# Reloading the sorted token rows of a mixture-of-experts layer: two DMA transfers per batch (1 and 14 tiles) in place of four (1, 3, 4 and 7)

## The chip, the cores and the metric

The kernel runs on one core of one Trainium2 chip. The metric is the device time of one execution in microseconds (us), as the median over runs. The core has five engines that matter here: TensorE (PE, its weight loads PEld), VectorE (DVE), ScalarE (ACT), GpSimd (POOL), and SyncE (SP), which issues nearly all plain DMA transfers.

## The reference, cut to what matters

A two-layer decoder on x of shape (4, 512, 128), four batches of 512 tokens. Layer 0 has neighbourhood attention, an additive cross attention that ends in a gate, and a mixture of eight experts of which each token takes two. Layer 1 has attention over the 32 largest scores, a cross attention, and another mixture. The change lies in the first mixture:

```
x = hidden_states.reshape(-1, H)
probs = softmax(x @ gate_w.T)
w, idx = top_k(probs, 2);  w = w / sum(w)
combine = zeros((T, E)).at[arange(T)[:, None], idx].add(w)
for each expert e:
    g, u = split(x @ gate_up[e].T, 2)
    out += combine[:, e, None] * (silu(g) * u @ down[e].T)
```

## The kernel before, in words

The mixture is computed sparsely. For each batch, VectorE ranks the eight logits of a token and gives each of its two copies a slot in a list that is sorted by expert, in which every expert begins at a multiple of 128. 2*512 copies and the padding fit in NT = 15 tiles of 128 rows (line 50). GpSimd writes the copies to their slots in a DRAM tensor `x_rows` with eight indirect DMAs of 64 KB (`scatter`, L1743, L1754). SyncE reads the sorted rows back into `x_tiles` (`load_rows`, L632, L642). Tile i is 128 tokens of one expert.

TensorE goes through the tiles in half steps, the words `t`, `g` and `u` of a sequence that is written out by hand (`half`, L863). Step n = -1 turns tile 0 (`turn_x`, L871, the transpose of L879). Step n = 0 turns tile 1 and multiplies tile 0 with the first half of the expert's weights (`mix_up`, L881, L887). After that every second step turns the next tile, two tiles' work being in flight: up projection L887, transposes L894 (`turn_h`), down projection L903 (`mix_down`). ScalarE copies the turned tile (L1163), takes the tanh (L1188) and copies the hidden part (L1170). VectorE multiplies the gate (L1527, L1529). ScalarE writes the result over the tile (L1175), and SyncE stores it to `y_rows` (L654, 64 KB each). GpSimd gathers the rows of each token from there with eight indirect DMAs (`gather`, L1758, L1766), and VectorE adds them up.

All engines walk the same list, `SEQUENCE` (L96), each taking the words that it knows, in order; an engine never passes a waiting word. The words around the change are `load_rows.b.g` for batch b and group g, which only SyncE knows. The tiles of a group come from one table:

```
X_GROUPS = ((0, 1), (1, 4), (4, 8), (8, NT))
...
def load_rows(b, g):
    first, end = X_GROUPS[g]
    if g == 0:
        eng.wait_ge(scattered, 2 * T * 16 * (b + 1))
...
    eng.dma_start(<x_tiles, tiles first to end>, x_rows[b % 2][first * 128:end * 128, :]...)\
        .then_inc(rows_loaded[g], 16)
...
def turn_x(i):
    for g, (first, end) in enumerate(X_GROUPS):
        if i == first:
            eng.wait_ge(rows_loaded[g], 16 * (b + 1))
```

So group 0 waits for the scatter of its batch, and from batch 1 on for all stores of the batch before (L641), since the tiles share the memory. The other groups wait for nothing. TensorE waits for a group at its first tile: 0, 1, 4 and 8. GpSimd waits for all groups of batch b-2 before it scatters batch b into the same DRAM tensor (L1751).

TensorE's own list mixes these half steps with other work: `rho` (L805), which reduces the tanh tiles of the cross attention for the next batches and waits for ScalarE's L1122, the attention of layer 0 (L768 to L776), and the attention of layer 1 (L961, L977, L984). The mixture of layer 1 comes last (L699 to L701, L1044).

Of the kernel before, what the change touches and what calls it, by code (L numbers as in the profile page):

```python
# [47 lines left out]
TWO_LOG2E = float(2 / np.log(2))  # L48
TANH_END = -7.99881172180175781
NT = 2 * S // 128 + E - 1  # L50
X_GROUPS = ((0, 1), (1, 4), (4, 8), (8, NT))
RANK_STEPS = 6
PLACE_STEPS = 6
SHARE_STEPS = 4
# [48 lines left out]
norm_a.1.1 turn.1 feature.1 rho_shift.0 rho_exp.0 fp.1 rrpr gate_sums.0.0 gate_sums.0.1 gate_sums.0.2 pow.0  # L103
gate_apply.0 norm_a.0.2 load_a.2 rprrprr turn_x2.0 p logits_x2.0 rank.0.0 rrp rank.0.1 positions.0 place.0.0 rr
place.0.1 r share_exp.0 share.0 rpr project.2 product.2.0 product.2.1 product.2.2 pr scatter.0.0 value.2 prr
scatter.0.1 product.2.3 scatter.0.2 scatter.0.3 score.2 load_rows.0.0 load_rows.0.1 load_rows.0.2 rpr rows.2
to_tokens.2 r load_rows.0.3 shift.2.0 tg shift.2.1 ptrtpg exp.2 g probability.2 rtgt input.2 rpg to_rows.2 rest.2 rtgr
spread.2.0 tgp blend.2.0 rrrtpg spread.2.1 rrrtp spread.2.2 blend.2.1 p spread.2.3 blend.2.2 rr blend.2.3 grp output.2
rr norm_a.2.1 tgrprtg turn.2 pp feature.2 fp.2 ts rho_rows.1 rho_turn.1 gtr rho_shift.1 sg rho_exp.1 tgt gate_sums.1.0
gr gate_sums.1.1 tgtsprs gate_sums.1.2 gtr pow.1 gt gate_apply.1 gtrsrgpp norm_a.1.2 tgrtg turn_x2.1 tgrr logits_x2.1  # L110
rank.1.0 tp rank.1.1 gtrgr positions.1 place.1.0 p load_a.3 r place.1.1 scatter.1.0 tgr project.3 product.3.0 tg
product.3.1 rptrp product.3.2 product.3.3 scatter.1.1 scatter.1.2 scatter.1.3 grr score.3 input.3 r rows.3 pp
to_tokens.3 r shift.3.0 r shift.3.1 value.3 tg exp.3 t probability.3 rrptgg to_rows.3 rptgt share_exp.1 r rest.3
spread.3.0 gtgr gather.0.0 p spread.3.1 blend.3.0 load_rows.1.0 load_rows.1.1 rpr load_rows.1.2 gather.0.1 gather.0.2
gather.0.3 r blend.3.1 load_rows.1.3 trpgrr spread.3.2 tptgr spread.3.3 rpg blend.3.2 combine.0.0 rrt blend.3.3 pgrrt
output.3 pgtr norm_a.3.1 g combine.0.1 tprgtpg rho_rows.2 t norm_b.0.1 g turn.3 rho_turn.2 t rho_shift.2 g share.1
rho_exp.2 tg gate_sums.2.0 feature.3 gate_sums.2.1 fp.3 gate_sums.2.2 turn_b.0.1 tgrtg kq.0 pow.2 gate_apply.2 tgtrg
norm_a.2.2 r v1.0 rp kscore.0.0 tgtg kscore.0.1 tpr top.0.0.0 grt top.0.0.1 g turn_x2.2 kscore.0.2 trpgrtg logits_x2.2
tr rank.2.0 g rank.2.1 tprpgt top.0.0.2 rrpgrr positions.2 place.2.0 tgrsrp top.0.0.3 kscore.0.3 tgprs top.0.2.0 tgr
keys.0 tg place.2.1 top.0.2.1 rpsrtgrtg kept.0.0 prtgt top.0.2.2 top.0.2.3 rg scatter.2.0 p scatter.2.1 rtgtg  # L120
context.0.0 scatter.2.2 scatter.2.3 load_rows.2.0 rr gather.1.0 load_rows.2.1 load_rows.2.2 kept.0.2 p context.0.2 p
kout.0 load_rows.2.3 rrtgptr gather.1.1 gather.1.2 r key_sums.0 rt norm_b.0.2 turn_b.0.2 p xscore.0 ggr gather.1.3
xshift.0 share_exp.2 prs combine.1.0 xexp.0 xsum.0 tg xturn.0 t xout.0 r residual.0.2 xadd.0 sgrprtp load_ctx.1 gtrr
norm_b.0.3 combine.1.1 rg turn_b.0.3 pp rho_rows.3 t residual.0.3 g rho_turn.3 rho_shift.3 tgtgt share.2 gt norm_b.1.1
gt router.0 rho_exp.3 gate_sums.3.0 g route.0 tgt route_exp.0 gate_sums.3.1 g turn_b.1.1 gate_sums.3.2 pow.3 tgtgtg
gate_apply.3 tg kq.1 tg v1.1 kscore.1.0 t norm_a.3.2 g turn_x2.3 kscore.1.1 top.1.0.0 tgt logits_x2.3 g rank.3.0 tgt
rank.3.1 g halves.0 tg positions.3 t place.3.0 place.3.1 gtgt top.1.0.1 scatter.3.0 g scatter.3.1 tg kscore.1.2
scatter.3.2 scatter.3.3 top.1.0.2 tgt keys.1 key_sums.1 top.1.0.3 gtg load_ctx.2 tg kept.1.0 load_rows.3.0
load_rows.3.1 load_rows.3.2 load_rows.3.3 kscore.1.3 tg top.1.2.0 top.1.2.1 tt top.1.2.2 share_exp.3 gg context.1.0
top.1.2.3 kept.1.2 t gather.2.0 g gather.2.1 gather.2.2 gather.2.3 tg combine.2.0 context.1.2 kout.1 tgtgt norm_b.1.2  # L130
gtg turn_b.1.2 tg weigh.0 tg xscore.1 residual.1.2 t xshift.1 gt xexp.1 xsum.1 g xturn.1 tg xout.1 t xadd.1 gtgt
norm_b.1.3 gtgtgtgtg residual.1.3 turn_b.1.3 tgt combine.2.1 router.1 gtg norm_b.2.1 route.1 tgtgtg route_exp.1
turn_b.2.1 tgt share.3 gtgtgtg kq.2 t v1.2 gtg kscore.2.0 kscore.2.1 keys.2 uu top.2.0.0 top.2.0.1 gather.3.0
kscore.2.2 gather.3.1 kscore.2.3 top.2.0.2 uu gather.3.2 uuu top.2.0.3 u kept.2.0 context.2.0 top.2.2.0 uu gather.3.3
u top.2.2.1 top.2.2.2 top.2.2.3 kept.2.2 uu key_sums.2 context.2.2 combine.3.0 u kout.2 uu norm_b.2.2 turn_b.2.2 uu
# [105 lines left out]
def decoder(nc, x_tok, x_T, ctx_cols, ctx_T, key_mask, const, expand, square, cols, rows, score_w, gate, router, rb2,  # L241
# [4 lines left out]
    with ctx:  # L246
# [3 lines left out]
        def sem(name):  # L250
            return ctx.enter_context(nc.semaphore(name))
# [265 lines left out]
        scattered = sem("scattered")  # L517
        rows_loaded = [sem(f"rows_loaded{g}") for g in range(len(X_GROUPS))]
        xT_psum = sem("xT_psum")
# [89 lines left out]
        def _(eng):  # L609
# [22 lines left out]
# [4 lines that stand above are left out]
# [58 lines left out]
        def _(eng):  # L694
# [168 lines left out]
            def half(b, n):  # L863
# [7 lines left out]
# [4 lines that stand above are left out]
                    if done + max(i - 2, 0) >= 1:  # L875
                        eng.wait_ge(hT_ready, done + max(i - 2, 0))
                    if i >= 1:
                        eng.wait_ge(xT_ready, done + i)
                    eng.transpose(P[5][:, 0:128], tile_rows[i], ident).then_inc(xT_psum, 1)  # L879
# [823 lines left out]
        def _(eng):  # L1703
# [39 lines left out]
            def scatter(b, t):  # L1743

                if t == 0:
# [4 lines left out]
                    else:  # L1750
                        for g in range(len(X_GROUPS)):  # L1751
                            eng.wait_ge(rows_loaded[g], 16 * (b - 1))
# [101 lines left out]
```

## Time and profile before

| what | value |
|---|---|
| median of 3 runs | 651.83 us (649.58 to 652.91) |
| the profiled execution's own time | 653.7 us |
| its span, first to last instruction | 651.9 us |
| PE busy | 593.6 us, 91% |
| DVE, ACT, POOL busy | 71%, 63%, 21% |
| mean granted TensorE clock | 0.961 of full |
| moved by DMA | 29.26 MB |

The profiled execution took 653.7 us, 1.8 us more than its span and 1.9 us more than the median. Times inside the trace count from the first instruction. A matmul's duration is modelled, so a busy TensorE is not one at its peak, and TensorE's clock is granted at one of two levels, 1.00 or 0.50 of full.

### The profile page before, as it was taken

To read this page: it belongs to the slowest core of one execution; us is meant where nothing else is said; L and a number is where in the kernel's file an instruction comes from. 1 tells how busy PE (TensorE), PEld (TensorE's weight loads), DVE (VectorE), ACT (ScalarE), POOL (GpSimd) and SP (SyncE) were. 2 spreads that over 40 slices of the span, in tenths; PEclk is the share of its full clock that TensorE was granted. 3 is DMA by queue.
4 is the path that set the end of the run, shared out by engine and by line. 5 is a ranking of instruction groups with operands and counts; after the bars stand their busy time and mean duration, and the time that the engine had idled before them with its cause. 6 is when DMAs were issued, how large, how long until landed. Compare 5 with 4: busy or idle time off the path is not lost.

```text
span 651.9 us, 10832 instructions
## 1 busy us (share of the span) xinstructions
PE 593.6 (91%) x3516; PEld 384.9 (59%) x3516; DVE 464.6 (71%) x1396; ACT 412.0 (63%) x798; POOL 139.4 (21%) x136
## 2 busy tenths in 40 slices
PE   3578997879999999999999999699999999999995
PEld 1262252326556454655555666467668897888885
DVE  3746756644586737887949889968659996996744
ACT  2108998969678988689888554254564455445541
POOL 1002002320181431103664104411013111001200
PEclk9588998989999999999999999699999999999999
DMA  8931000120001130000130001300001000000000
GB/s 279 411 140 38 2 1 0 55 76 10 5 18 59 33 93 17 14 13 13 43 108 5 22 13 46 108 9 18 20 24 29 2 17 2 1 0 18 1 18 18
DMA packets 28182, 29.26 MB, mean 45 GB/s; under 512 B 4952, under 2 KB 24288, under 8 KB 27744
## 3 DMA queue, kind: packets, MB, share of 16 engines
q1 hardware_dynamic: 26080, 24.36, 11.3%
q0 software_dynamic: 2048, 4.20, 2.3%
q8 instruction: 31, 0.51, 0.3%
q14 instruction: 23, 0.19, 0.1%
HBM read 19.51 MB, written 9.04 MB: 44 GB/s over the span
## 4 chain that ended last, share of the span: by engine, by line
PE 67%; issue 6%; DVE 3%; ACT 3%; POOL 1%; DMA 1%; POOLq 0%; SPq 0%; DVEq 0%; ACTq 0%
PE bank L887 16%; PE bank L903 8%; PE bank L805 7%; PE bank L1044 7%; PE bank L894 4%; PE bank L984 2%; PE bank L961 2%; PE bank L776 2%; PE bank L699 2%; PE bank L700 2%; PE bank L701 2%; PE bank L879 1%; PE bank L977 1%; POOL x_rows L1754 1%; PE bank L858 1%
## 5 line engine op out<-in xcount | busy, mean ns | idle before, releaser
L1122 ACT ACTIVATE a_big<-feat,txt_cols 128x512 f32<-128x512 f32 x252 | 162.1, 713 | 4.6 <-PE bank L805 4.3
L887 PE MATMUL bank<-gup_sb,x_cols 128*128 x240 | 125.5, 609 | 0.5 <-ACT x_cols L1163 0.4
L805 PE MATMUL bank<-a_big,score_pad 128*32 128x512 f32 x616 | 103.6, 625 | 3.7 <-ACT a_big L1122 3.1
L1237 ACT ACTIVATE a_big<-bank,cols_sb 128x512 f32<-128x512 f32 x72 | 49.2, 688 | 56.6 <-PE bank L701 55.8
L1527 DVE SCALAR_TENSOR_TENSOR gated_sb<-gated_sb,bank 128x256 f32<-128x256 f32 x120 | 50.0, 417 | 43.9 <-ACT gated_sb L1188 43.3
L903 PEld LDWEIGHTS bank<-down_sb,hid_sb 128*128 128x128 f32 x480 | 62.3, 191 | 31.6 <-issue 31.6
L1044 PEld LDWEIGHTS bank<-rw_sb,a_big 128*128 128x128 f32 x576 | 69.4, 192 | 2.8
L1044 PE MATMUL bank<-rw_sb,a_big 128*128 128x128 f32 x576 | 69.9, 275 | 0.0
L903 PE MATMUL bank<-down_sb,hid_sb 128*128 x480 | 64.0, 276 | 2.6 <-ACT hid_sb L1170 2.6
L1188 ACT ACTIVATE gated_sb<-bank 128x256 f32<-128x256 f32 x120 | 45.9, 383 | 29.8 <-PE bank L887 29.1
L1720 POOL TENSOR_TENSOR b_rstd<-b_var,neg_half 128x4 f32<-128x4 f32 x16 | 16.4, 1023 | 182.2 <-DVE b_var L1268 182.2
L1529 DVE SCALAR_TENSOR_TENSOR gated_sb<-gated_sb,bank 128x256 f32<-128x256 f32 x120 | 50.5, 421 | 4.1
L805 PEld LDWEIGHTS bank<-a_big,score_pad 128*32 128x32 f32 x616 | 18.8, 110 | 48.7 <-ACT a_big L1122 23.3
L1754 POOL DMA_INDIRECT x_rows<-a_x,slots x32 | 32.4, 1013 | 52.8 <-DVE slots L1497 42.6
L887 PEld LDWEIGHTS bank<-gup_sb,x_cols 128*128 128x128 f32 x240 | 38.3, 198 | 8.5 <-issue 7.6
L1561 DVE MAX8 top<-b_big 128x8 f32<-128x512 f32 x64 | 41.2, 679 | 2.5 <-ACT b_big L1212 2.4
L1564 DVE MATCH_REPLACE8 b_big<-top,b_big 128x512 f32<-128x512 f32 x64 | 42.7, 673 | 0.0
L1766 POOL DMA_INDIRECT picked_sb<-y_rows,slots x32 | 30.6, 957 | 48.7 <-DMA y_rows<-x_tiles 33.8
L1170 ACT ACTIVATE hid_sb<-bank 128x512 f32<-128x512 f32 x60 | 35.6, 593 | 8.2 <-PE bank L894 7.9
L1739 POOL TENSOR_SCALAR a_big<-feat,txt_cols 128x512 f32<-128x512 f32 x18 | 29.0, 1619 | 44.2 <-PE bank L805 38.1
L894 PE MATMUL bank<-const_sb,gated_sb 128*128 128x128 f32 x240 | 37.0, 277 | 0.2 <-DVE gated_sb L1529 0.2
L894 PEld LDWEIGHTS bank<-const_sb,gated_sb 128*128 128x128 f32 x240 | 27.6, 142 | 15.8 <-DVE gated_sb L1529 8.5
(280 smaller groups left out, 1002.7 us busy)
## 6 DMA issues: line engine op xcount, KB each, us to landing
gup_sb<-gup SPq DMA_DIRECT2D x1, 4096.0 KB, 15.5
y_rows<-x_tiles SPq DMA_DIRECT2D x60, 64.0 KB, 1.5
down_sb<-down SPq DMA_DIRECT2D x1, 2048.0 KB, 17.3
x_rows<-b_y SPq DMA_DIRECT2D x2, 960.0 KB, 10.4
x_tiles<-x_rows SPq DMA_DIRECT2D x4, 448.0 KB
rw_sb<-rw SPq DMA_DIRECT2D x1, 1152.0 KB, 19.6
a_qT<-x_T SPq DMA_DIRECT2D x4, 256.0 KB, 2.6
a_tok<-x_tok SPq DMA_DIRECT2D x4, 256.0 KB, 3.0
```

The source lines that it names most:

```text
L805: last = mm(P[2][32 * j:32 * j + 32, :], score_pad[:, 31 - i:63 - i], ring[k % RING], start=(i == 0), stop=(KCOL * (i + 1) + j >= KEYS))
L887: mm(P[3 + h][:, :], x_col[i % 2], part[:, bass.ds(at_of[i], I0)], start=True, stop=True)\
L894: last = eng.transpose(tile(P[5], c), tile(gated[i % 2], c), ident)
L903: last = mm(tile(P[7], i % 4), tile(hid_T[i % 2], c), w, start=(c == 0), stop=(c == C0 - 1))
L1044: last = mm(tile(bank, t), hid6[v % 2][:, c * S + t * 128:c * S + (t + 1) * 128], w, start=(c == 0), stop=(c == C1 - 1))
L1122: act(ring[(k + j) % RING], feat[b][:, :], ACT.Tanh, bias=txt_cols[:, c:c + 1])\
L1188: act(gated[i % 2][:, h * 256:(h + 1) * 256], P[3 + h][:, 0:256], ACT.Tanh, scale=0.5)\
L1237: act(hid6[u % 2][:, c * S:(c + 1) * S], P[5 + n % 2][:, :], ACT.Gelu, bias=col("rb1", n))\
L1527: stt(at, at, 1.0, P[3 + h][:, 0:256], ALU.add, ALU.mult).then_inc(gate_half, 1)
L1529: stt(at, at, 0.5, P[3 + h][:, 256:512], ALU.mult, ALU.mult).then_inc(gated_ready, 1)
L1561: eng.max(top8[:, 8 * t:8 * t + 8], work_sb[t] if r else score_sb[t]).then_inc(top_found, 1)
L1564: eng.match_replace(work_sb[t], top8[:, 8 * t:8 * t + 8], work_sb[t] if r else score_sb[t], -BIG)\
```

## The change

The table has two groups instead of four, and the words `load_rows.b.2` and `load_rows.b.3` are taken out of the sequence for the four batches. The other two words stay where they are. No other word moves; the rest of the printed difference is the text of the sequence set anew in lines. What follows from the table: the second transfer carries tiles 1 to 14 (896 KB), TensorE waits at tiles 0 and 1 only, GpSimd waits for two counters instead of four, and there are two semaphores fewer.

```
-X_GROUPS = ((0, 1), (1, 4), (4, 8), (8, NT))
+X_GROUPS = ((0, 1), (1, NT))
...
-scatter.0.1 product.2.3 scatter.0.2 scatter.0.3 score.2 load_rows.0.0 load_rows.0.1 load_rows.0.2 rpr rows.2
-to_tokens.2 r load_rows.0.3 shift.2.0 tg shift.2.1 ptrtpg exp.2 g probability.2 rtgt input.2 rpg to_rows.2 rest.2 rtgr
+scatter.0.1 product.2.3 scatter.0.2 scatter.0.3 score.2 load_rows.0.0 load_rows.0.1 rpr rows.2 to_tokens.2 r shift.2.0
+tg shift.2.1 ptrtpg exp.2 g probability.2 rtgt input.2 rpg to_rows.2 rest.2 rtgr spread.2.0 tgp blend.2.0 rrrtpg
...
```

## Rows read from the trace of the kernel before

**Rows 1.** The page, busy time by engine, and the granted clock in 40 slices

```profile
PE 593.6 (91%) x3516; PEld 384.9 (59%) x3516; DVE 464.6 (71%) x1396; ACT 412.0 (63%) x798; POOL 139.4 (21%) x136
...
PEclk9588998989999999999999999699999999999999
```

**Rows 2.** The page, the chain that ended last, shares by engine

```profile
PE 67%; issue 6%; DVE 3%; ACT 3%; POOL 1%; DMA 1%; POOLq 0%; SPq 0%; DVEq 0%; ACTq 0%
```

**Rows 3.** SyncE's timeline: start, time until the last issue is done, issues

```profile
236.76 1.88 SPq L642 DMA_DIRECT2D x_tiles<-x_rows  x4
...
328.30 1.89 SPq L642 DMA_DIRECT2D x_tiles<-x_rows  x4
...
411.06 1.88 SPq L642 DMA_DIRECT2D x_tiles<-x_rows  x4
```

**Rows 4.** DMA issues of 409 to 420 us: size, us from issue to landing

```profile
x_tiles<-x_rows SPq DMA_DIRECT2D x1, 192.0 KB, 2.8
...
x_tiles<-x_rows SPq DMA_DIRECT2D x1, 64.0 KB, 1.8
```

**Rows 5.** The chain at batch 0's load: start, us, what

```profile
135.28 1.78 DMA x_tiles<-x_rows
...
137.10 0.47 PE bank L879
137.57 1.87 PE bank L805 x8
139.44 0.41 PE bank L879
```

**Rows 6.** Windows of batch 0's load: length, busy per engine, clock, DMA share, GB/s

```profile
137.00:137.50 0.50, 0.40 (x1) 0.18 (x1) 0.00 (x0) 0.00 (x0) 0.00 (x0) 0.50 0.60 179
137.50:138.00 0.50, 0.50 (x5) 0.20 (x8) 0.00 (x0) 0.39 (x2) 0.00 (x0) 0.50 1.07 297
...
139.50:140.00 0.50, 0.50 (x2) 0.48 (x3) 0.00 (x0) 0.12 (x1) 0.00 (x0) 0.50 1.04 299
140.00:140.50 0.50, 0.50 (x2) 0.08 (x1) 0.00 (x0) 0.16 (x1) 0.00 (x0) 0.68 0.15 39
```

**Rows 7.** Windows of 1 us during the setup's two 960 KB DRAM fills (L680)

```profile
16.00:17.00 1.00, 0.68 (x4) 0.23 (x8) 1.00 (x3) 0.00 (x0) 0.00 (x0) 0.50 1.15 347
```

**Rows 8.** Windows at the end of batch 1's load

```profile
243.00:243.50 0.50, 0.50 (x4) 0.41 (x3) 0.07 (x1) 0.50 (x2) 0.48 (x1) 1.00 0.48 115
243.50:244.00 0.50, 0.50 (x4) 0.41 (x3) 0.50 (x1) 0.50 (x2) 0.22 (x1) 1.00 0.00 0
```

**Rows 9.** Timeline, TensorE turning tile 1 of batches 1 and 2

```profile
243.70 0.27 PE L879 MATMUL bank<-const_sb,x_tiles 128*128 128x128 f32 x1
...
336.92 0.33 PE L879 MATMUL bank<-const_sb,x_tiles 128*128 128x128 f32 x1
```

**Rows 10.** A window at the end of batch 2's load

```profile
334.00:335.00 1.00, 1.00 (x10) 0.62 (x13) 0.23 (x1) 1.00 (x3) 0.94 (x1) 1.00 0.40 95
```

**Rows 11.** The chain at batch 3's load

```profile
411.43 2.81 DMA x_tiles<-x_rows
...
414.28 0.48 PE bank L879
414.75 3.41 PE bank L887 x4
```

**Rows 12.** Windows of batch 3's load and after

```profile
414.27:417.00 2.73, 2.72 (x4) 1.28 (x5) 2.73 (x8) 0.66 (x2) 1.92 (x3) 0.50 0.78 220
417.00:420.50 3.50, 2.72 (x10) 1.62 (x9) 3.30 (x9) 0.98 (x2) 2.80 (x3) 0.50 0.28 72
420.50:423.50 3.00, 3.00 (x16) 3.00 (x15) 2.73 (x9) 0.60 (x1) 0.94 (x1) 0.50 0.20 49
423.50:424.00 0.50, 0.50 (x6) 0.50 (x6) 0.00 (x0) 0.00 (x0) 0.00 (x0) 0.87 0.00 0
```

**Rows 13.** Timeline, GpSimd's first of eight gathers beside batch 3's load

```profile
411.92 0.98 POOL L1766 DMA_INDIRECT picked_sb<-y_rows,slots  x1 [4.37 <-issue]
```

More of the change, by code:

```diff
@@ L105 @@
 place.0.1 r share_exp.0 share.0 rpr project.2 product.2.0 product.2.1 product.2.2 pr scatter.0.0 value.2 prr
-scatter.0.1 product.2.3 scatter.0.2 scatter.0.3 score.2 load_rows.0.0 load_rows.0.1 load_rows.0.2 rpr rows.2
-to_tokens.2 r load_rows.0.3 shift.2.0 tg shift.2.1 ptrtpg exp.2 g probability.2 rtgt input.2 rpg to_rows.2 rest.2 rtgr
-spread.2.0 tgp blend.2.0 rrrtpg spread.2.1 rrrtp spread.2.2 blend.2.1 p spread.2.3 blend.2.2 rr blend.2.3 grp output.2
-rr norm_a.2.1 tgrprtg turn.2 pp feature.2 fp.2 ts rho_rows.1 rho_turn.1 gtr rho_shift.1 sg rho_exp.1 tgt gate_sums.1.0
@@ L110 @@
[L110 to L129, printed above, removed]
@@ L130 @@
-top.1.2.3 kept.1.2 t gather.2.0 g gather.2.1 gather.2.2 gather.2.3 tg combine.2.0 context.1.2 kout.1 tgtgt norm_b.1.2
-gtg turn_b.1.2 tg weigh.0 tg xscore.1 residual.1.2 t xshift.1 gt xexp.1 xsum.1 g xturn.1 tg xout.1 t xadd.1 gtgt
-norm_b.1.3 gtgtgtgtg residual.1.3 turn_b.1.3 tgt combine.2.1 router.1 gtg norm_b.2.1 route.1 tgtgtg route_exp.1
+scatter.0.1 product.2.3 scatter.0.2 scatter.0.3 score.2 load_rows.0.0 load_rows.0.1 rpr rows.2 to_tokens.2 r shift.2.0
+tg shift.2.1 ptrtpg exp.2 g probability.2 rtgt input.2 rpg to_rows.2 rest.2 rtgr spread.2.0 tgp blend.2.0 rrrtpg
@@ new lines @@
+spread.2.1 rrrtp spread.2.2 blend.2.1 p spread.2.3 blend.2.2 rr blend.2.3 grp output.2 rr norm_a.2.1 tgrprtg turn.2 pp
+feature.2 fp.2 ts rho_rows.1 rho_turn.1 gtr rho_shift.1 sg rho_exp.1 tgt gate_sums.1.0 gr gate_sums.1.1 tgtsprs
+gate_sums.1.2 gtr pow.1 gt gate_apply.1 gtrsrgpp norm_a.1.2 tgrtg turn_x2.1 tgrr logits_x2.1 rank.1.0 tp rank.1.1
+gtrgr positions.1 place.1.0 p load_a.3 r place.1.1 scatter.1.0 tgr project.3 product.3.0 tg product.3.1 rptrp
+product.3.2 product.3.3 scatter.1.1 scatter.1.2 scatter.1.3 grr score.3 input.3 r rows.3 pp to_tokens.3 r shift.3.0 r
@@ new lines @@
+shift.3.1 value.3 tg exp.3 t probability.3 rrptgg to_rows.3 rptgt share_exp.1 r rest.3 spread.3.0 gtgr gather.0.0 p
+spread.3.1 blend.3.0 load_rows.1.0 load_rows.1.1 rpr gather.0.1 gather.0.2 gather.0.3 r blend.3.1 trpgrr spread.3.2
+tptgr spread.3.3 rpg blend.3.2 combine.0.0 rrt blend.3.3 pgrrt output.3 pgtr norm_a.3.1 g combine.0.1 tprgtpg
+rho_rows.2 t norm_b.0.1 g turn.3 rho_turn.2 t rho_shift.2 g share.1 rho_exp.2 tg gate_sums.2.0 feature.3 gate_sums.2.1
+fp.3 gate_sums.2.2 turn_b.0.1 tgrtg kq.0 pow.2 gate_apply.2 tgtrg norm_a.2.2 r v1.0 rp kscore.0.0 tgtg kscore.0.1 tpr
@@ new lines @@
+top.0.0.0 grt top.0.0.1 g turn_x2.2 kscore.0.2 trpgrtg logits_x2.2 tr rank.2.0 g rank.2.1 tprpgt top.0.0.2 rrpgrr
+positions.2 place.2.0 tgrsrp top.0.0.3 kscore.0.3 tgprs top.0.2.0 tgr keys.0 tg place.2.1 top.0.2.1 rpsrtgrtg kept.0.0
+prtgt top.0.2.2 top.0.2.3 rg scatter.2.0 p scatter.2.1 rtgtg context.0.0 scatter.2.2 scatter.2.3 load_rows.2.0 rr
+gather.1.0 load_rows.2.1 kept.0.2 p context.0.2 p kout.0 rrtgptr gather.1.1 gather.1.2 r key_sums.0 rt norm_b.0.2
+turn_b.0.2 p xscore.0 ggr gather.1.3 xshift.0 share_exp.2 prs combine.1.0 xexp.0 xsum.0 tg xturn.0 t xout.0 r
@@ new lines @@
+residual.0.2 xadd.0 sgrprtp load_ctx.1 gtrr norm_b.0.3 combine.1.1 rg turn_b.0.3 pp rho_rows.3 t residual.0.3 g
+rho_turn.3 rho_shift.3 tgtgt share.2 gt norm_b.1.1 gt router.0 rho_exp.3 gate_sums.3.0 g route.0 tgt route_exp.0
+gate_sums.3.1 g turn_b.1.1 gate_sums.3.2 pow.3 tgtgtg gate_apply.3 tg kq.1 tg v1.1 kscore.1.0 t norm_a.3.2 g turn_x2.3
+kscore.1.1 top.1.0.0 tgt logits_x2.3 g rank.3.0 tgt rank.3.1 g halves.0 tg positions.3 t place.3.0 place.3.1 gtgt
+top.1.0.1 scatter.3.0 g scatter.3.1 tg kscore.1.2 scatter.3.2 scatter.3.3 top.1.0.2 tgt keys.1 key_sums.1 top.1.0.3
@@ L133 @@
+gtg load_ctx.2 tg kept.1.0 load_rows.3.0 load_rows.3.1 kscore.1.3 tg top.1.2.0 top.1.2.1 tt top.1.2.2 share_exp.3 gg
+context.1.0 top.1.2.3 kept.1.2 t gather.2.0 g gather.2.1 gather.2.2 gather.2.3 tg combine.2.0 context.1.2 kout.1 tgtgt
+norm_b.1.2 gtg turn_b.1.2 tg weigh.0 tg xscore.1 residual.1.2 t xshift.1 gt xexp.1 xsum.1 g xturn.1 tg xout.1 t xadd.1
+gtgt norm_b.1.3 gtgtgtgtg residual.1.3 turn_b.1.3 tgt combine.2.1 router.1 gtg norm_b.2.1 route.1 tgtgtg route_exp.1
 turn_b.2.1 tgt share.3 gtgtgtg kq.2 t v1.2 gtg kscore.2.0 kscore.2.1 keys.2 uu top.2.0.0 top.2.0.1 gather.3.0
```

## The prediction

> **What bounds the kernel now.** The page comes first. TensorE is busy 91% of the span [rows 1], and the chain that ended last spends 67% of it on TensorE and 1% on DMA [rows 2]. So a change to a transfer counts only where TensorE stands still for it, and then nearly in full. The clock line shows a second thing: in slice 26, around 408 to 424 us, the mean granted clock falls to 0.6 [rows 1]. That is where batch 3's rows are loaded.
>
> The next question is where TensorE waits for `x_tiles`. SyncE issues the four transfers of a batch within 1.9 us, at 236.8, 328.3 and 411.1 us [rows 3]; the chain has batch 0's at 135.28 [rows 5]. The 64 KB transfer lands 1.8 us after its issue and the 192 KB one behind it 2.8 us after its own [rows 4]. In two batches the chain itself runs through the load. In batch 0 TensorE waits for tile 0 until 137.10, works 1.87 us on `rho`, and turns tile 1 at 139.44 without a wait for data [rows 5]. In batch 3 it turns tile 1 at 414.28, directly when the 192 KB transfer has landed (411.43 + 2.81) [rows 11]. In batches 1 and 2 tile 1 is turned at 243.70 and 336.92 [rows 9].
>
> **The change, part by part.** The first transfer stays as it is: same 64 KB, same place, nothing ahead of it. Nothing for tile 0.
>
> Two of four issues go. SyncE spends 1.88 us on four [rows 3], so it is done some 0.9 us sooner. What is queued behind them there, a load of the context and the first store of the batch, comes later and hides it. I take nothing. TensorE loses two waits a batch, for tiles 4 and 8, and GpSimd two for the scatters of batches 2 and 3. All had long been met; no row prices them apart. Nothing to some hundredths of a us each lies well inside the range; I take nothing.
>
> What costs is tile 1. Its counter now rises when all fourteen tiles are in. The issue of the second transfer starts some 0.32 us behind the first (135.6, 237.1, 328.6, 411.4). When does it land? No row shows a single load of 896 KB, so I bound it. From below: the 64 KB transfer's 1.8 us [rows 4], plus 832 KB (0.85 MB) more at the 330 GB/s or so between the 297 and 299 GB/s of this load [rows 6] and the 347 of the 960 KB fills [rows 7], 2.6 us: 4.4 us. From above: it ends no sooner than four transfers did. In batch 0 the flow dies out in the window that ends at 140.5 (39 GB/s in it [rows 6]), the last bytes at about 140.3, and the counter rises some 0.5 us behind its data: 140.8, or 5.2 us after issue. I take the middle, 4.8.
>
> Batch 0: 135.6 + 4.8 = 140.4, against a TensorE that is ready at 139.44 [rows 5]. A new wait of 1.0 us (0.6 to 1.4). Behind it in TensorE's queue stand both halves of tile 0's up projection and the next `rho`; ScalarE's copy of tile 1 and its tanh of tile 0 wait for them, and VectorE for ScalarE. The chain goes through TensorE here, so I count it in full.
>
> Batch 1: the flow stops by 243.5 (115 GB/s in the last half us, none in the next) [rows 8], gathers included, and tile 1 is turned at 243.70 [rows 9]. The lower bound is 237.1 + 4.4 plus a share for gathers, about 242.3, the upper 243.9. I take 0; the range gets 0 to 0.3. Its cover is the attention and `rho` work that TensorE has before it.
>
> Batch 2: data flow ebbs in the window that ends at 335.0 (95 GB/s, gathers included) [rows 10], and tile 1 is turned at 336.92 [rows 9]. Nothing, with over 1 us of cover.
>
> Batch 3: here TensorE waits already, so every us later counts. GpSimd issues gathers of 64 KB from 411.92 on, one each 1.25 us [rows 13], and about three share the DMA engines with the load: 0.6 us. From below 411.4 + 4.4 + 0.6 = 416.4. From above: the flow before runs at 220 GB/s up to 417.0 and at 72 GB/s in the 3.5 us behind it [rows 12], which the remaining gathers nearly fill, so the load's end, with its counter, is 417.8 at the latest. I take 417.1. Against 414.28 that is 2.8 us (2.1 to 3.5). VectorE has work of its own up to 423 (2.73 of 2.73 us busy [rows 12]), but the next it needs of TensorE are products of this queue; I count all of it.
>
> The clock: it stood at 0.50 (1.2 of 2.4 GHz) when batch 0's load was in, and was back by 140.5, after TensorE had stood still and then worked from 137.1 on [rows 5, 6]. In batch 3 it stayed at 0.50 to about 423.6, 9.3 us after TensorE had begun again at 414.3 [rows 11, 12], with a gap of 0.8 us in 3.5 on the way (2.72 busy [rows 12]). With a gap of 1.0 us now in batch 0, the clock may stay down for another stretch like the 3.3 us there; at half speed that is 1.7 us. In batch 3, the work begins 2.8 us later: if the clock returns at 423.6 all the same, 2.8 us of work run at full speed that did not, a gain of 1.4; if it returns a stretch later, the cost is up to 1.7. Together -1.4 to +3.4. I take +0.5, near nothing, since batch 3 can go either way and batch 0 only up.
>
> Sum: 1.0 + 0 + 0 + 2.8 + 0.5 = 4.3 us. Against the profiled execution that is 653.7 + 4.3 = 658.0. That execution lies 1.9 us above the median of the three runs; from the median I get 651.83 + 4.3 = 656.1 us.
>
> The Trainium skill (DMA: Bandwidth & Descriptors, Anatomy of one DMA) has a fixed part of about 2.0 us and the bytes at 436 GB/s beside it. By that an estimate for 896 KB is 4.1 us, below my lower bound, and the sum would be about 2 us. Its advice on bandwidth in the same page, to batch towards 1 MiB, speaks for the change; it looks at throughput, and here one tile is waited for.
>
> **The rivals.** *Not slower: the large transfer lands early.* Alone in the queue it flows at the 347 GB/s of the fills [rows 7], 1.8 + 2.45 = 4.25 us, and takes its turns before the gathers. Batch 0 then waits 0.4 us (139.85), batch 3 until 415.65, 1.4 us, and the clock's return at 423.6 gives 0.7 back: +1.1, so 652.9 us. It decides from a landing under 4.4 us. For it: a fill runs that fast. Against it: that rate is reached only once a flow has built up; the first windows here have 179 GB/s [rows 6]. The skill's 4.1 us (same page and section) points this way.
>
> *One transfer flows slowly.* The 179 GB/s come while only the first two transfers have begun, 297 once the others have joined [rows 6]. If one transfer by itself stays at 179, it lands 1.8 + 4.8 = 6.6 us after issue: batch 0 +2.8, batch 1 +0.3, batch 3 +4.3, clock +0.5: 659.7 us. Against it stand the fills, which are single transfers one behind the other [rows 7].
>
> *The clock stays down in both places* for one more stretch: 3.8 + 3.4 = 7.2, so 659.0 us. For it: batch 3 of before, where it stayed down through a gap.
>
> *Faster: the low stretches shrink.* The same landing of 4.25 us, and the later start of the work lets the clock come back with the first matmuls in both places. The 9.3 us and the 3.3 us at half speed then cost nothing of their 4.6 and 1.6: 0.4 + 1.4 - 4.6 - 1.6 = -4.4, so 647.4 us. Nothing in the rows makes it likely; a longer standstill ahead of the work speaks against it.
>
> **How the numbers follow.** 0.5% is 3.3 us, about what a measurement of this kernel can tell from no change. Chances: my forecast 0.49, of which a quarter falls below +3.3; early landing 0.27; slow flow 0.09; clock 0.11; faster 0.04. Slower by over 0.5%: 0.37 + 0.09 + 0.11, less 0.02 for the spread of the runs: 0.55. Same 0.41, faster 0.04. The forecast's own terms give 1.3 to 8.6 at their extremes (0.6 + 2.1 - 1.4; 1.4 + 0.3 + 3.5 + 3.4). The range reaches down to the early landing and up past the two slow cases: 652.3 to 660.3.
>
> **What would show it.** The profile of the changed kernel should have the 896 KB transfer landing 4.4 to 5.3 us after issue in batch 0 and 5 to 6.4 in batch 3; a new DMA wait of about 1 us ahead of L879 near 139.5; batch 3's wait for tile 1 ending near 417 by the old clock of the trace; no DMA wait ahead of L879 in batches 1 and 2; and the spans from there to the end as long as before. The prediction is wrong if the waits appear and the time does not follow, for then slack further on takes them in, or if the clock line has a digit of 6 or lower in one slice more or less.

## The result, and the profile after

The changed kernel takes 658.2 us (median of 4 runs, 656.92 to 660.65); beside it the kernel before took 652.37 us. The ratio is 1.0102, with a 95% interval of 1.0079 to 1.0126: slower by about 6 us. (The ratio that comes with a measurement is not the quotient of the two medians, which is 1.0089 here. The medians differ by 5.8 us, and the ratio stands for 6.6 us. Below, a difference that stands behind a ratio is worked out from it.) The forecast was 4.3 us slower, 656.1 us in 652.3 to 660.3. Sign and place were right, and the size was about a third too small.

The profiled execution is a typical one, 658.12 us with a span of 656.3. All line numbers are one lower than before. First the page: busy time by engine, the granted clock in 40 slices, and the chain that ended last by engine.

```profile
PE 593.3 (90%) x3516; PEld 383.5 (58%) x3516; DVE 464.6 (71%) x1396; ACT 411.8 (63%) x798; POOL 139.3 (21%) x136
...
PEclk9587999979999999999999999799999999999999
...
PE 67%; issue 6%; ACT 3%; DVE 2%; DMA 2%; POOL 1%; POOLq 0%; SPq 0%; DVEq 0%; ACTq 0%
```

TensorE is busy for as long as before [rows 1], while the span has grown by 4.4 us, and DMA's share of the chain has risen from 1% [rows 2] to 2%. So the time should lie where TensorE stands still for a transfer. SyncE's timeline gives the clock by which the batches can be compared: start of the load's first issue, time until the last issue is done, number of issues.

```profile
136.42 0.80 SPq L641 DMA_DIRECT2D x_tiles<-x_rows  x2
...
240.59 0.80 SPq L641 DMA_DIRECT2D x_tiles<-x_rows  x2
...
333.03 0.80 SPq L641 DMA_DIRECT2D x_tiles<-x_rows  x2
...
414.68 0.80 SPq L641 DMA_DIRECT2D x_tiles<-x_rows  x2
```

Against [rows 3, 5] the four loads begin 1.1, 3.8, 4.7 and 3.6 us later, and the end comes 4.4 us later. So between these two executions 1.1 us was there before the first load, 2.7 came between the loads of batches 0 and 1, 0.9 between 1 and 2, -1.1 between 2 and 3, and 0.8 from batch 3's load to the end. The 0.9 and the -1.1 are SyncE's alone. TensorE turns tile 1 of batch 1 3.83 us later than before and that of batch 2 3.77 us later (the rows stand below and in [rows 9]), so it loses nothing between them. The same two amounts show in both kernels below that load batches 1 and 2 with 1 and 14 tiles. SyncE waits 1.1 us there for GpSimd's last scatter, and before it waited 0.2; why the scatter lands later is open. The chain of waits at batch 0's load shows the 2.7:

```profile
136.79 5.45 DMA x_tiles<-x_rows
...
142.28 0.47 PE bank L878
...
146.74 0.26 PE bank L878
```

The 896 KB transfer takes 5.45 us from issue to landing, and TensorE turns tile 1 at 142.28, 5.86 us after the load's first issue. Before, it was 139.44 - 135.28 = 4.16 us [rows 5]. That is 1.7 us of wait. The timeline of TensorE has the standstill itself, with its releaser:

```profile
138.47 1.94 PE L804 MATMUL bank<-a_big,score_pad 128*32 128x512 f32 x8
142.28 0.47 PE L878 MATMUL bank<-const_sb,x_tiles 128*128 128x128 f32 x1 [1.87 <-DMA x_tiles<-x_rows]
```

The other 1.0 us is the clock. From the turn of tile 1 to that of tile 2 the chain takes 4.46 us (142.28 to 146.74), where before it took 3.42 (139.44 [rows 5] to 142.86), with the same work in it. The chain before has there

```profile
142.86 0.26 PE bank L879
```

In windows (length, busy per engine with counts, granted clock, DMA share, GB/s) the clock is at 0.50 for 6.8 us, where before it was at 0.50 for 3.4 us and back by 140.5 [rows 6]:

```profile
138.30:145.10 6.80, 4.93 (x13) 1.51 (x14) 0.18 (x1) 2.37 (x6) 0.00 (x0) 0.50 0.47 125
```

Why 5.45 us and not 4.8? The same view in half microseconds shows how the flow builds up:

```profile
138.29:138.79 0.50, 0.50 (x5) 0.23 (x9) 0.00 (x0) 0.21 (x2) 0.00 (x0) 0.55 0.62 95
138.79:139.29 0.50, 0.50 (x4) 0.00 (x0) 0.00 (x0) 0.50 (x2) 0.00 (x0) 0.50 0.94 258
139.29:139.79 0.50, 0.50 (x8) 0.00 (x0) 0.00 (x0) 0.50 (x2) 0.00 (x0) 0.50 1.07 325
139.79:140.29 0.50, 0.50 (x4) 0.00 (x0) 0.00 (x0) 0.28 (x1) 0.00 (x0) 0.50 1.14 346
...
141.29:141.79 0.50, 0.00 (x0) 0.00 (x0) 0.00 (x0) 0.00 (x0) 0.00 (x0) 0.50 0.31 74
```

From 1.5 to 2 us after the large transfer's issue 95 GB/s flow, in the next half microsecond 258, and only then 325 to 346. The first part is slow and the rest is fast. With four transfers the flow was slow at its start as well (179 GB/s and then 297 [rows 6]), and its last bytes came some 5.0 us after the first issue, against some 5.2 now. So the large transfer is hardly slower than the four. It only has one landing, at the end.

In batches 1 and 2 the landing is later still. The largest number of each of these lines is the large transfer's time, 6.3 us in batch 1 and 6.1 in batch 2, so it lands at about 247.2 and 339.5 us. Tile 1 is turned there at 247.53 and 340.69, with nothing in brackets ahead of it: no wait, but in batch 1 with only 0.3 us to spare.

```profile
DMA to landing us min/median/max: 1.9/4.1/6.3
...
DMA to landing us min/median/max: 1.9/4.0/6.1
```

```profile
247.53 0.27 PE L878 MATMUL bank<-const_sb,x_tiles 128*128 128x128 f32 x1
...
340.69 0.33 PE L878 MATMUL bank<-const_sb,x_tiles 128*128 128x128 f32 x1
```

Batch 3, the chain and then the windows:

```profile
415.04 5.43 DMA x_tiles<-x_rows
...
420.52 0.48 PE bank L878
```

```profile
421.00:425.00 4.00, 4.00 (x8) 1.69 (x7) 1.32 (x4) 1.04 (x3) 3.08 (x4) 0.50 0.23 60
425.00:425.50 0.50, 0.23 (x2) 0.00 (x0) 0.47 (x2) 0.24 (x1) 0.27 (x1) 0.94 0.09 25
```

Tile 1 is turned 5.84 us after the load's first issue; before it was 414.28 - 411.06 = 3.22 [rows 3, 11]. That is 2.6 us more wait. But the clock returns at about 425.1, 4.6 us after TensorE has begun again, where before it took 9.3 [rows 12]. From the turn of tile 1 to that of tile 2 the chain takes 7.96 us (420.52 to 428.48), and before it took 9.76 (414.28 to 424.04). So in this execution the clock gave 1.8 us back and 0.8 us is left.

### The profile page after: what moved, and what is told of

Same layout as the page of the kernel before. It is cut to its first block, busy times and chain, and to the rows that moved or that the text cites. A ratio compares the mean times of both kernels' runs of the same rounds, so it can differ in the third digit from the quotient of the medians.

```text
span 656.3 us, 10822 instructions
## 1 busy us (share of the span) xinstructions
PE 593.3 (90%) x3516; PEld 383.5 (58%) x3516; DVE 464.6 (71%) x1396; ACT 411.8 (63%) x798; POOL 139.3 (21%) x136
## 4 chain that ended last, share of the span: by engine, by line
PE 67%; issue 6%; ACT 3%; DVE 2%; DMA 2%; POOL 1%; POOLq 0%; SPq 0%; DVEq 0%; ACTq 0%
PE bank L886 16%; PE bank L902 8%; PE bank L804 7%; PE bank L1043 7%; PE bank L893 4%; PE bank L983 2%; PE bank L960 2%; PE bank L775 2%; PE bank L698 2%; PE bank L699 2%; PE bank L700 2%; DMA x_tiles<-x_rows 2%; PE bank L878 1%; PE bank L976 1%; POOL x_rows L1753 1%
## 5 line engine op out<-in xcount | busy, mean ns | idle before, releaser
L886 PE MATMUL bank<-gup_sb,x_cols 128*128 x240 | 126.5, 614 | 0.5 <-ACT x_cols L1162 0.5
L886 PEld LDWEIGHTS bank<-gup_sb,x_cols 128*128 128x128 f32 x240 | 38.5, 199 | 8.8 <-issue 8.0
```

The lines of the kernel that those rows point to most:

```text
L886: mm(P[3 + h][:, :], x_col[i % 2], part[:, bass.ds(at_of[i], I0)], start=True, stop=True)\
```

## The experiments

All kernels start from the kernel before, unless it is said otherwise. The kernel before was timed again with each group of them, so its median is 651.52, 653.0, 652.71 or 652.59 us. Where a kernel needs a table of groups per batch, its lines lie 7 further down: the transpose of L879 is L886 there, the up projection L894, `rho` L812, the attention of layer 1 L984 and L991.

**One batch at a time.** Batch 0 alone with two transfers (FOUR stands here for the four groups, which the kernel writes out):

```
-X_GROUPS = ((0, 1), (1, 4), (4, 8), (8, NT))
+FOUR = ((0, 1), (1, 4), (4, 8), (8, NT))
+X_GROUPS = (((0, 1), (1, NT)), FOUR, FOUR, FOUR)
```

> Only batch 0 loads its rows in two transfers, the other three in four. Theory (tile 1 is waited for, batch by batch): the 896 KB transfer lands 5.4 us after its issue, TensorE's wait for tile 1 there is 1.7 us longer, and with the longer low clock the kernel is 2 to 3 us slower than before. Rival (the loss is general: fewer and larger transfers, or a later start ahead of batch 0, cost by themselves): less than 1 us or more than 4 us.

655.6 us against 651.52, ratio 1.0056 (1.0037 to 1.0074): 3.7 us slower, with an interval of 2.4 to 4.8. That is more than the 2 to 3 expected of the theory. The rival's "more than 4" is not shut out by this number; the next three kernels decide against it. The chain has

```profile
136.86 5.36 DMA x_tiles<-x_rows
```

and the clock is low for all of the next 10.2 us:

```profile
137.00:147.20 10.20, 7.28 (x22) 1.87 (x22) 1.46 (x5) 3.69 (x9) 0.00 (x0) 0.50 0.34 96
```

Then batch 3 alone:

```
+X_GROUPS = (FOUR, FOUR, FOUR, ((0, 1), (1, NT)))
```

> Only batch 3 loads its rows in two transfers. Theory: the wait for tile 1 ends 2.3 to 2.6 us later than before, measured from the first issue of the load, and the time rises by 1 to 3 us, less where the clock comes back sooner; with the batch 0 kernel the two differences add up to the whole one, 5.8 us within about 1. Rival (batches 1 and 2, or the start, hold part of the loss): the two add up to under 4 us.

655.31 us against 651.52, ratio 1.005 (1.003 to 1.0069): 3.3 us slower, a little above the expected 1 to 3. The two differences add up to 1.06% and the whole change is 1.02%, so batches 1 and 2 and the start hold none of it that can be seen. The intervals leave room for some 2 us, and the turns of tile 1 above leave none for batches 1 and 2. The profiled execution of this kernel had a long stretch at the low clock:

```profile
413.17 5.57 DMA x_tiles<-x_rows
```

```profile
414.50:428.00 13.50, 8.92 (x28) 6.08 (x29) 10.38 (x26) 2.63 (x7) 6.76 (x8) 0.50 0.39 107
```

That is over 13.5 us at the low level, where the changed kernel had 6.8 and the kernel before 10.2. The batch 0 kernel, with four transfers in batch 3 like the kernel before, has

```profile
417.00:423.50 6.50, 5.22 (x10) 2.36 (x10) 6.45 (x16) 1.61 (x6) 4.98 (x6) 0.50 0.71 193
```

So the 0.8 us of batch 3 above compares an execution with a short low stretch to one with a long one; over many executions its share is 3.3 us.

The profiles of all these kernels together price the two batches better than one pair does. The table has means of single executions: the kernels with 64 or 192 KB behind the first tile and the same order of words there, against those with 896 KB.

| | 64 or 192 KB | 896 KB |
|---|---|---|
| batch 0: first issue to the turn of tile 1 | 3.98 us (6 kernels) | 5.85 us (3) |
| batch 0: first issue to batch 1's first issue | 102.04 us | 104.99 us |
| batch 0: time at the low clock | 4.0 us | 9.1 us |
| batch 3: first issue to the turn of tile 1 | 2.95 us (4 kernels) | 5.91 us (2) |
| batch 3: first issue to the end | 238.93 us | 242.51 us |
| batch 3: time at the low clock | 6.0 us | 10.3 us |

The single values do not overlap: 101.5 to 102.7 us against 104.2 to 105.7 in batch 0, and 238.0 to 240.8 against 241.6 and 243.4 in batch 3. Batch 0 costs 2.9 us by this and batch 3 costs 3.6, together 6.5. The later turns of tile 1 account for 1.9 and 3.0 of that. The remaining 1.7 us go with the longer low clock.

**Two transfers, but tile 1 in the first.**

```
+X_GROUPS = (((0, 2), (2, NT)),) * 4
```

> Two transfers in all batches, but tiles 0 and 1 together (128 KB) and thirteen behind them. As many transfers as in the changed kernel, nearly as large. Theory: tile 0 comes some 0.3 us later, tile 1 with it, tile 2 is needed over 4 us later; the time is that of before within 1.5 us, or up to 2 us faster since batch 3's wait for the 192 KB transfer goes. Rival (two transfers are slow because they are two and large): about 5 us slower, as the changed kernel.

652.53 us against 651.52, ratio 1.0009 (0.9986 to 1.0031): no difference. There are as few transfers as in the changed kernel and the large one has 832 KB, so neither the number nor the size costs anything near 6 us. This is the experiment that carries the most. The first transfer, with 128 KB, lands 2.16 us after issue, 0.4 later than with one tile, and in neither of the two batches does TensorE wait for rows a second time:

```profile
136.65 2.16 DMA x_tiles<-x_rows
```

**Three transfers, 1, 3 and 11 tiles.**

```
+X_GROUPS = (((0, 1), (1, 4), (4, NT)),) * 4
```

> Three transfers: 1, 3 and 11 tiles. One issue less per batch, tile 1 as before. Theory: the time of before within 1 us. Rival (merging costs in itself, or the later start of about 1.1 us that the changed kernel showed ahead of batch 0 belongs to it): 1 to 3 us slower.

652.48 us against 651.52, ratio 1.0 (0.9982 to 1.0019). Merging the last two costs nothing and brings nothing, within some 1.2 us. The 1.1 us by which the changed kernel was late ahead of batch 0 are no effect of the change. The scatter's last DMA starts at 133.03 before and at 134.18 after, and in the twelve experiments at 132.97 to 134.91. In three of them that have four transfers and the order of before up to that place it starts at 134.49 to 134.57. It is a spread of executions.

**Three transfers, 1, 1 and 13 tiles.**

```
+X_GROUPS = (((0, 1), (1, 2), (2, NT)),) * 4
```

> Three transfers: 1, 1 and 13 tiles. Theory (only the arrival of tile 1 counts, and it grows with the size of the transfer that carries it): tile 1 lands 1.8 to 2.2 us after its issue where the 192 KB transfer took 2.8; batch 3 gains 0.3 to 0.8 us, batch 0 nothing; the time of before within 1.5 us. Rival (a transfer of 832 KB hurts by itself): 3 us or more slower.

652.14 us against 652.71, ratio 0.9999 (0.9975 to 1.0022). In batch 3 tile 1 is turned 0.8 us after tile 0, 0.6 us sooner than before, and no wait for it is left. The gain is too small to be measured:

```profile
413.00 1.78 DMA x_tiles<-x_rows
414.83 0.35 PE bank L886
415.62 0.30 PE bank L886
```

**Three transfers, 1, 7 and 7 tiles**, between the two kernels.

```
+X_GROUPS = (((0, 1), (1, 8), (8, NT)),) * 4
```

> Three transfers: 1, 7 and 7 tiles, so tile 1 comes with 448 KB. Theory: between 2.8 us for 192 KB and 5.45 us for 896 KB this lands 3.6 to 4.0 us after issue, just about when TensorE is ready in batch 0, and 0.8 to 1.2 us later than before in batch 3; the time rises by 0.5 to 2 us. Rival (a step, not a slope: any merge past the old three tiles costs what the changed kernel shows): 5 us or more slower.

655.19 us against 652.71, ratio 1.0045 (1.0021 to 1.0069): 2.9 us slower, more than the 0.5 to 2 that were expected. It is a slope, not a step. The 448 KB land after 4.12 us in batch 0 (later than my 3.6 to 4.0) and 3.75 us in batch 3. In batch 0:

```profile
136.99 4.12 DMA x_tiles<-x_rows
```

Tile 1 is turned only 0.5 us later in batch 0 than in the left column of the table and 1.2 us later in batch 3, which is 1.8 us in all. In this profile the stretch behind batch 0's load is 104.53 us, 2.5 longer than that column's, with the clock low for 6.8 us, and in batch 3 the clock is low for 10.2 us. So here too the low clock behind a wait adds to it.

With the other kernels this gives a curve of landing against size, in batches 0 and 3: 64 KB 1.7 to 1.9 us, 128 KB 2.2, 192 KB 2.4 to 2.8, 448 KB 3.75 to 4.1, 896 KB 5.4 to 5.7, and 6.6 once (the second of the kernels with cover below). All but the largest had other transfers behind them on the same DMA engines. From 64 to 448 KB (0.39 MB in 1.9 to 2.4 us) it rises as at 160 to 210 GB/s, from 448 to 896 KB (0.46 MB in 1.3 to 1.8 us) as at 250 to 350.

**Cover for batch 3's load.** TensorE could do part of layer 1's attention while it waits:

```
-load_rows.3.1 load_rows.3.2 load_rows.3.3 kscore.1.3 tg top.1.2.0 top.1.2.1 tt top.1.2.2 share_exp.3 gg context.1.0
+load_rows.3.1 load_rows.3.2 load_rows.3.3 kscore.1.3 context.1.0 tg top.1.2.0 top.1.2.1 tt top.1.2.2 share_exp.3 gg
```

> Four transfers as before; one word of the sequence, context.1.0, moves ahead of batch 3's first half steps, so that TensorE has eight transposes and their products to do (about 5 us) while batch 3's rows come in. Theory: its standstill of 3.0 and 1.1 us ahead of tiles 0 and 1 goes, and so does the low clock of 10.2 us that follows: 3 to 7 us faster than before. Rival (the chain there is the load and VectorE's own work up to 423 us, TensorE's standstill costs little): within 1.5 us of before.

652.51 us against 653.0, ratio 0.998 (0.9957 to 1.0003). The theory fell and the rival held. In the profile TensorE no longer waits for the load, and the clock stays high beside it; it is low for 3.4 us only, from about 427.5 on. Yet little comes of it. The chain says why:

```profile
412.80 1.19 DVE top L1561 x2
...
424.40 0.62 DVE b_big L1571 x2
425.02 0.04 issue
425.06 0.67 PE bank L977 x4
```

It runs through VectorE's search for the 32 largest scores, with the gates of the tiles between its rounds. VectorE is busy there from 405 us up to 425, and TensorE needs the result for L977. That is the next bound, and the load is not on it here. The executions agree: from batch 3's first load issue (413.67) to the end of the span (652.1) this one is 2.4 us shorter than the kernel before (411.06 to 651.9), but the kernel with two transfers in batch 0 alone, which covers nothing in batch 3, is 2.2 us shorter there as well (415.7 to 654.4), with a low clock that had gone by 424. Both low stretches in batch 3 are shorter than the one of before. What the cover takes away is mostly the bad luck of the one execution that I had read.

The same move with two transfers everywhere:

```
+X_GROUPS = (((0, 1), (1, NT)),) * 4
```

> The same move with two transfers in every batch. Theory: batch 3's load of 5.4 us is now covered too, so two transfers cost only what batch 0 loses, 2 to 3 us more than the kernel with four transfers and the same move. Rival (large transfers cost wherever they are): 5 to 6 us more than that kernel, as without the move.

657.08 us against 653.0, ratio 1.0062 (1.0038 to 1.0085), which is 0.8% or 5.4 us above the kernel with four transfers and the same move: what I expected of the rival. It does not speak for the rival, though, since the load was not covered. By the traces 3.1 us of it arise between the loads of batches 0 and 1 (105.73 us against 102.66) and 2.5 behind batch 3's first issue (416.48 to 657.4, against 413.67 to 652.1). The chain and VectorE's timeline have the reason:

```profile
416.84 6.61 DMA x_tiles<-x_rows
```

```profile
425.17 0.42 DVE L1534 SCALAR_TENSOR_TENSOR gated_sb<-gated_sb,bank 128x256 f32<-128x256 f32 x1 [2.02 <-ACT gated_sb L1195]
```

Tile 0's gate words stand on VectorE's list between the rounds of the search. TensorE puts the up projection of tile 0 behind the turn of tile 1 (L871, L887), so the gate, and with it the rest of the search, waits for tile 1. TensorE stands still for tile 1 for 3.4 us, and the chain goes from the load over its up projection to VectorE's gate and on through the search. The load had been covered in part on TensorE and had become the wait of VectorE.

**Cover in batch 0.** The first move, and one `rho` word ahead of tile 0:

```
-to_tokens.2 r load_rows.0.3 shift.2.0 tg shift.2.1 ptrtpg exp.2 ...
+to_tokens.2 r load_rows.0.3 shift.2.0 ptg shift.2.1 trtpg exp.2 ...
```

> Four transfers, context.1.0 moved as in the kernel before it, and in batch 0 one rho word (eight matmuls, 2 us) moved ahead of tile 0's transpose, where TensorE stands still for 3 us. Theory: another 0.5 to 2 us faster than with the first move alone. Rival: the tanh tiles of that word are not ready, or ScalarE sets the pace there: no change from the first move alone.

652.56 us against 653.0, ratio 0.9993 (0.9972 to 1.0015): no difference from the first move alone, where 0.5 to 2 us had been expected. With `rho` taken from between the tiles, TensorE now waits for the 192 KB transfer, and ends where it was:

```profile
137.09 2.71 DMA x_tiles<-x_rows
```

**Both loads off the path**, with two transfers and with four. In batch 0 a second `rho` word goes between tiles 0 and 1; in batch 3 the gate words go behind the search as well:

```
-... shift.2.0 tg shift.2.1 ptrtpg exp.2 ...
+... shift.2.0 tg shift.2.1 prpttg exp.2 ...
...
-... kscore.1.3 tg top.1.2.0 top.1.2.1 tt top.1.2.2 share_exp.3 gg context.1.0
-top.1.2.3 kept.1.2 t gather.2.0 g ... tg combine.2.0 context.1.2 kout.1 ...
+... kscore.1.3 context.1.0 tg top.1.2.0 top.1.2.1 tt top.1.2.2 share_exp.3
+top.1.2.3 kept.1.2 gg context.1.2 t gather.2.0 g ... tg combine.2.0 kout.1 ...
```

> Two transfers, with both loads covered on all engines. In batch 0 a second rho word stands between tiles 0 and 1 (2 us of TensorE). In batch 3 context.1.0 moves ahead of the tiles as before, and the gate words of VectorE, which in the last try kept its search for the largest scores waiting, move behind kept.1.2, with context.1.2 behind them. Theory: no wait for tile 1 is left on the path, so the time is that of the next kernel, with four transfers and the same order, within 1.5 us. Rival (a large transfer costs through contention or the clock even when nobody waits): 3 us or more above it.

> Four transfers and the same order. The measure for the kernel before it. Theory: 0 to 3 us faster than before the change, since VectorE's own work to about 424 us bounds batch 3 and TensorE's standstill ahead of it was worth 1.2 us only. Rival: moving the gate words delays the tiles behind them, and it is 1 to 3 us slower.

657.85 us with two transfers (ratio 1.0087, 1.0058 to 1.0116) and 658.39 us with four (1.0111, 1.0074 to 1.0148), both against 652.71. Two answers. First, with nobody on the path waiting for tile 1, no loss of two transfers against four can be seen. The quotient of the two ratios is 0.998, and from their intervals I estimate 0.993 to 1.002 for it, so a loss of 1.5 us could still hide in it, but not the rival's 3 us. The pair of profiles alone would not show it: the kernel with two is 2.2 us slower behind batch 0's load (104.36 us against 102.20, with 6.8 and 3.4 us at the low clock) and 2.3 us faster behind batch 3's (242.19 against 244.45, with 3.4 and 6.8). In batch 3 of the kernel with two, TensorE still waits 2.5 us for tile 1, but the chain is VectorE's up to 423.70, so this wait is free:

```profile
423.08 0.62 DVE b_big L1578 x2
...
423.75 0.67 PE bank L984 x4
```

Second, the order itself is bad: over 5 us slower with four transfers, in the rival's direction and beyond its 1 to 3 us. So this pair shows less than the kernel with 2 and 13 tiles does, since another limit could hide a small cost. In the kernel with four, VectorE runs dry once the search and the late gates are through, 5.4 us until the next gate, since no tile had been started for it:

```profile
430.63 0.42 DVE L1527 SCALAR_TENSOR_TENSOR gated_sb<-gated_sb,bank 128x256 f32<-128x256 f32 x1 [5.43 <-ACT gated_sb L1188]
```

**The two that did no harm, together**: 1, 1 and 13 tiles, and `context.1.0` moved.

```
+X_GROUPS = (((0, 1), (1, 2), (2, NT)),) * 4
...
+... kscore.1.3 context.1.0 tg top.1.2.0 top.1.2.1 tt top.1.2.2 share_exp.3 gg
```

> Transfers of 1, 1 and 13 tiles, with context.1.0 moved ahead of batch 3's tiles. Theory: tile 1 is waited for nowhere, and batch 3 is bounded by VectorE's search, as in the kernel with four transfers and that move: 0 to 2 us faster than before the change, 5 to 8 us faster than the changed kernel. Rival (batch 3's gate words, queued on VectorE between the rounds of that search, take the saving back): no difference from before the change.

651.94 us against 652.59, ratio 0.9985 (0.9967 to 1.0004). The lowest median of all, about 0.15% below the kernel before, which this measurement can't tell from nothing, and by the two ratios over 1% below the changed one. The profile has a wait that is new: in batch 3, where the tiles now begin sooner, TensorE stands still for 1.6 us for the 832 KB ahead of tile 2. The chain is VectorE's there, so it costs nothing that can be seen.

```profile
419.71 0.33 PE L886 MATMUL bank<-const_sb,x_tiles 128*128 128x128 f32 x1 [1.59 <-DMA x_tiles<-x_rows]
```

## Why the prediction was right, point by point

- *A transfer counts only where TensorE stands still for it, and then nearly in full.* The first half is right: with tile 1 in the first transfer, or in one of its own, the large transfer costs nothing that can be seen, and with the wait off the path neither (657.85 against 658.39 us). "Nearly in full" holds where TensorE bounds the stretch, and there the low clock behind the wait comes on top. In batch 3 VectorE's search is a second bound just behind it: the 0.6 us that the kernel with 1, 1 and 13 tiles saves there, and the whole standstill that the cover saves, could not be measured.
- *SyncE's issues and the dropped waits are worth nothing.* Right within some 1.2 us: three transfers and four have a ratio of 1.0 (0.9982 to 1.0019).
- *The landing of 896 KB, 4.8 us (4.4 to 5.2).* Too short: 5.36 to 5.57 us where the order of the kernel before was kept and it was waited for. My lower bound took the full rate from behind the first 64 KB on, and my upper bound said that one large transfer ends no later than four do. Neither is so: the flow builds up slowly even when 896 KB are outstanding, and the counter rose 5.82 us after the load's first issue, where the upper bound had 5.5. The 179 GB/s of [rows 6], which I had left to a rival, come near what its first part has, and the fills' rate [rows 7] what the rest has.
- *Batch 0, 1.0 us.* It is 1.7 us of wait. With the clock the pair of profiles has 2.7, the kernel with batch 0 alone 3.7.
- *Batches 1 and 2, nothing.* Right, but in batch 1 with 0.3 us to spare, since there the landing took 6.3 us.
- *Batch 3, 2.8 us.* 2.6 in the pair of profiles, and 3.0 by the means of the table. That this is near is partly luck: the landing took longer than the 4.8 us of the sum, and the 0.6 us that I had added for the gathers did not show, since the landing was 5.43 us beside them and 5.45 without them in batch 0. With the clock the kernel with batch 3 alone is 3.3 us slower.
- *The clock, +0.5 (-1.4 to +3.4).* In the pair of profiles +1.0 in batch 0 and -1.8 in batch 3. The differences of the single-batch kernels ask for more than these waits by 2.0 us in batch 0 and 0.7 in batch 3. The executions that were only timed have no trace, but the profiles of the experiments point the same way: the clock is low for 9.1 us in batch 0 with 896 KB and for 4.0 without, and the stretches hold 1.7 us beyond the later turns of tile 1. So the sum of 4.3 us fell short of 5.8 to 6.6 in two terms. The waits were 3.8 us in it and came to 4.3 in the pair of profiles and 4.8 by the means, and the clock was 0.5 and came to some 1.7. That the spans of the first two profiles differ by 4.4 us, nearly the forecast, is chance: 1.1 us of it lie ahead of the first load, and batch 3's clock gave 1.8 back.
- *The rivals.* Early landing (4.25 us) is out, and so is the 4.1 us worked out from the Trainium skill (DMA: Bandwidth & Descriptors, Anatomy of one DMA), by the measured 5.4. The slow flow (6.6 us in batch 0) is out as well; the truth lies between. "The clock stays down in both places" is half true: it happened in batch 0 in all three profiles with 896 KB and the old order (6.8, 10.2 and 10.2 us), while in batch 3 it was 6.8 and 13.7 us against 3.4 to 10.2. It came nearest to the size that was measured, 7.2 us against 5.8 to 6.6, on top of a wait that was itself too small.
- *The signs.* Batch 0's landing of 5.45 us lies just outside the 4.4 to 5.3 that I had named, batch 3's of 5.43 inside its 5 to 6.4. By the old clock of the trace batch 3's wait ends at 416.9, and no wait is left in batches 1 and 2, as said. One sign of being wrong did show: the clock line lost its 6 in slice 26, which is a 7 now, and has one digit of 6 or lower less. It stands for the shorter low stretch in this one execution, so the sign says more about the profiled execution than about the change.

## What to carry to other kernels

When loads are merged, look only at who waits for the first part: here the second tile was needed some 4 us after the first issue in batch 0 and sooner in batch 3, and the transfer that brings it must be small. What is needed later could come in one piece, tried up to 832 KB; once the tiles began sooner, tile 2 was waited for as well. Work that is to cover a load has to be checked on every engine that walks the same order: taken from TensorE's path, the same load came back through the gate operations in VectorE's queue. And where the clock can fall in a standstill, compare medians, or several profiles, before an edit is priced by one.

## What the runs showed of the hardware

- A load of 896 KB in rows of 512 bytes does not flow at its full rate from the start. In batch 0 it had 95 GB/s 1.5 to 2 us after its issue, 258 in the next half microsecond and 325 to 346 then. Four transfers in its place had 179 and 297 GB/s before they came to 326. By size the landing rises as at 160 to 210 GB/s up to 448 KB and as at 250 to 350 beyond.
- Beside the gathers in batch 3 the large transfer landed after 5.43 us, without them in batch 0 after 5.45. In batches 1 and 2 it took 6.3 and 6.1 us, and in batch 3 of the covered kernel with two transfers 6.61. Why it took longer there is open.
- The low clock after a standstill for a load lasted 3.4, 6.8, 10.2 or 13.7 us, and the load does not settle which. In batch 3 it was 10.2 us in the kernel before and 6.8 in the batch 0 kernel, with the same four transfers; with two it was 6.8 us in the changed kernel and 13.7 in the batch 3 kernel. In batch 0 the large transfer shifts it: 6.8, 10.2 and 10.2 us with 896 KB to wait for, against 3.4 in five and 6.8 in one of the six profiles with a small one.
